# Second mixture of experts: 35 tiles written out, and a tile's transpose moved behind the down product

## The edit

The loop over groups of four tiles is gone: all 35 tiles are written out on TensorE, ScalarE and VectorE. In TensorE's `body(n)` the transpose of the rows of tile n+2 moves from the beginning to the end, behind the down product of tile n; in VectorE's the copy of these tokens moves from the beginning to the end, behind the copy of result n. The expert number is loaded once per tile and kept for the next; before, each loop iteration, and the last three tiles, began with two loads.

```diff
                 kept = None
-                for n in range(4):
-                    kept = body(n // 2, n % 2, n == 0, False, kept, (n, 0), ((n + 2) % 4, (n + 2) // 4))
-                with engine.Fori(0, (NTILE - 7) // 4) as j:
-                    kept = None
-                    for r in range(4):
-                        kept = body(2 * j + 2 + r // 2, r % 2, False, False, kept,
-                                    (r, j + 1), ((r + 2) % 4, j + 1 + (r + 2) // 4))
-                kept = None
-                for n in range(NTILE - 3, NTILE):
-                    kept = body(n // 2, n % 2, False, n == NTILE - 1, kept, (n % 4, n // 4),
+                for n in range(NTILE):
+                    kept = body(n // 2, n % 2, n == 0, n == NTILE - 1, kept, (n % 4, n // 4),
                                 ((n + 2) % 4, (n + 2) // 4))
...
@@ TensorE @@
-                    if not (isinstance(n, int) and n + 2 >= NTILE):
-                        take(i + 1, u, ahead)
                     e = expert(n) if kept is None else kept
...
                     t.then_inc(s_Y, 1)
+                    if n + 2 < NTILE:
+                        take(i + 1, u, ahead)
                     return None if last else next_e
...
@@ VectorE @@
-                    if not (isinstance(n, int) and n + 2 >= NTILE):
-                        tokens(i + 1, u)
                     if not last:
                         product(i + u, 1 - u)
...
                     v.tensor_copy(res[q][:], psY[:, 0:C]).then_inc(s_y, 1)
+                    if n + 2 < NTILE:
+                        tokens(i + 1, u)
```

## The computation

```python
def _L1_ffn_ref(x, norm_weight, router_weight, gate_up_weight, down_weight, residual_alpha):
    DIM, HID, E, TOP_K = 128, 352, 8, 2
    normed = _rmsnorm(x, norm_weight)
    probs = jax.nn.softmax(jnp.einsum('bsd,ed->bse', normed, router_weight), axis=-1)
    topk_w, topk_idx = jax.lax.top_k(probs, TOP_K)
    topk_w = topk_w / jnp.sum(topk_w, axis=-1, keepdims=True)
    combine = jnp.sum(jax.nn.one_hot(topk_idx, E) * topk_w[..., None], axis=-2)
    moe_out = jnp.zeros_like(x)
    for e in range(E):
        gu = jnp.einsum('bsd,hd->bsh', normed, gate_up_weight[e])
        gate, up = gu[..., :HID], gu[..., HID:]
        out_e = jnp.einsum('bsh,dh->bsd', jax.nn.silu(gate) * up, down_weight[e])
        moe_out = moe_out + combine[..., e, None] * out_e
    return x + jnp.clip(residual_alpha, -0.5, 2.0) * moe_out
...
x = x + jnp.tanh(g_ffn[1]) * _L1_ffn_ref(_layernorm(x), ...)
```

## Baseline

| | before |
|---|---|
| median of 3 runs | 1424.17 us (1423.62 to 1425.79) |
| profiled execution, its own time | 1425.81 us |
| its span in the trace | 1424.0 us |
| PE busy | 1174.5 us (82%) |
| DVE busy | 952.7 us (67%) |
| POOL busy | 482.6 us (34%) |
| second mixture's first transpose of rows to last result copy | 1286.9 to 1403.6 us |

### Its profile

One profiled execution on the slowest core, in us unless ns is written; L12 is line 12 of the kernel. 1 busy time (PEld: TensorE's weight loads), 2 busy tenths in 40 slices (PEclk: granted clock), 3 DMA queues, 4 the chain that ended last, 5 costly groups with the idle time before them and its releaser, 6 DMA issues. The chain is left out here.

```text
span 1424.0 us, 37656 instructions
## 1 busy us (share of the span) xinstructions
PE 1174.5 (82%) x13596; PEld 760.8 (53%) x13597; DVE 952.7 (67%) x2187; ACT 629.7 (44%) x1023; POOL 482.6 (34%) x472
## 2 busy tenths in 40 slices
PE   4898875696369969999999999999999999646873
PEld 2565653474125635666656666566666666434652
DVE  4465667321778847888878888787887878583333
ACT  2111114243215536656565665656656565522331
POOL 0000004576123233434334353343534433005662
PEclk9999996798569989999999999999999999957997
DMA  7599975596338989898898988989889886021113
GB/s 214 192 308 306 312 205 143 146 233 165 102 102 166 249 150 184 164 181 168 169 181 168 181 168 167 183 166 183 169 168 182 169 183 120 2 89 30 40 39 95
DMA packets 275677, 232.89 MB, mean 164 GB/s; under 512 B 64769, under 2 KB 260617, under 8 KB 275500
## 3 DMA queue, kind: packets, MB, share of 16 engines
q1 hardware_dynamic: 270332, 221.89, 68.6%
q0 software_dynamic: 4480, 8.01, 2.3%
q10 hardware_dynamic: 816, 2.36, 0.5%
HBM read 180.49 MB, written 51.81 MB: 163 GB/s over the span
## 5 line engine op out<-in xcount | busy, mean ns | idle before, releaser
L1498 DVE TENSOR_REDUCE at_mx<-at_psR 112x1 f32<-112x500 f32 x768 | 480.1, 671 | 33.5 <-PE at_psR L1322 6.8
L1419 ACT ACTIVATE at_prob<-at_psS 128x896 f32<-128x896 f32 (+1 forms) x384 | 352.0, 917 | 178.9 <-PE at_psS L1359 174.2
L1322 PE MATMUL at_psR<-all_kst,at_qmx 96*128 96x500 bf16 x768 | 261.9, 383 | 21.8 <-POOL at_qmx L1584 10.4
L1359 PE MATMUL at_psS<-at_qst,all_kst 120*128 120x112 bf16 (+1 forms) x3072 | 217.5, 214 | 8.7 <-DVE at_qst L1510 8.1
L1377 PE MATMUL at_psO<-at_prob,at_val 128*17 128x112 f32 x6144 | 223.2, 262 | 0.6 <-ACT at_prob L1419 0.5
L1359 PEld LDWEIGHTS at_psS<-at_qst,all_kst 120*128 120x128 bf16 (+1 forms) x3072 | 180.5, 100 | 55.2 <-issue 36.4
L1571 POOL TENSOR_TENSOR at_kparts<-at_krest,at_zeros 128x500 bf16<-128x500 f32 x90 | 112.0, 1245 | 265.7 <-DVE at_krest L1491 265.6
L1377 PEld LDWEIGHTS at_psO<-at_prob,at_val 128*17 128x17 f32 x6144 | 125.3, 96 | 120.4 <-issue 98.1
L1435 ACT COPY at_val<-at_psR 128x256 f32<-128x256 f32 (+2 forms) x224 | 73.2, 342 | 163.0 <-PE at_psR L1330 163.0
L1584 POOL TENSOR_TENSOR at_qmx<-at_qraw,at_qmask 96x896 bf16<-96x896 bf16 x32 | 60.1, 1879 | 209.7 <-DMA at_qraw<-q_parts 193.6
L1330 PEld LDWEIGHTS at_psR<-all_c_wvT,at_ctxT 128*128 128x128 f32 (+1 forms) x768 | 102.8, 189 | 38.4 <-DVE at_mx L1498 37.4
(11 more groups left out here) (264 smaller groups left out, 1497.2 us busy)
## 6 DMA issues: line engine op xcount, KB each, us to landing
all_kst<-k_parts SPq DMA_DIRECT2D x96, 375.0 KB, 6.7
k_parts<-at_kparts SPq DMA_DIRECT2D x270, 125.0 KB
vi_side<-in_ctx SPq DMA_DIRECT2D x32, 768.0 KB, 7.8
vi_ctxT<-in_ctxT SPq DMA_DIRECT2D x16, 1500.0 KB, 9.6
all_kst<-k_parts SPq DMA_DIRECT2D x96, 250.0 KB, 7.4
at_ctxT<-in_ctxT SPq DMA_DIRECT2D x32, 750.0 KB
all_kst<-k_parts SPq DMA_DIRECT2D x96, 125.0 KB, 8.1
ff_w<-in_L_w SPq DMA_DIRECT2D x32, 256.0 KB, 4.3
```

What stands on the lines that cost most here:

```text
L1322: last = nc.tensor.matmul(R[:, 0:KT], qmx[w][:, PW * p:PW * p + P], kst[w][0:SR, p, KT * i:KT * i + KT], start=True, stop=True)
L1359: last = nc.tensor.matmul(psS[0:n, j % 2, p // 4, PW * (p % 4):PW * (p % 4) + PW], kst[u][:, p, P * j:P * j + n], qst[u][:, PW * p:PW * p ...
L1419: nc.scalar.activation(prob[j % 2][0:n, :].rearrange("p (a q) -> p a q", a=2), psS[0:n, j % 2, :, 0:QW // 2], ACT.Exp).then_inc(s_exp, 1)
L1498: v.reduce_max(mx[:, i, p:p + 1], R[0:PW, 0:KT], axis=AX_X).then_inc(freed, 1)
```

## On the chip

The edit saved 0.59% of the run time.

| | before | after |
|---|---|---|
| median of 5 runs each | 1425.79 us (1423.62 to 1430.31) | 1417.78 us (1413.18 to 1419.0) |
| profiled execution, its own time | 1425.81 us | 1419.0 us |
| its span in the trace | 1424.0 us | 1417.2 us |
| PE busy | 1174.5 us | 1181.7 us |

The ratio is 0.9941 with a 95% interval of 0.9919 to 0.9963: by 1425.8 us that is 8.4 us less, between 5.3 and 11.5. The prediction was 1416 us, 1410 to 1422.

What follows compares the result with a forecast made beforehand. TensorE's order of work was taken to bound the kernel: 3.08 us a tile falling to about 2.81, 34 x 0.27 = 9.2 us less, minus 1 us for waiting tiles, so 1424.2 - 8 = 1416 us, range 1410 to 1422.

Steps and rivals of the forecast that it cites:

- The sum: Down products of the second mixture: a tile goes from 3.08 to about 2.81 us, 34 x 0.27 = 9.2 us less.
- a ring through the token copy: Down product to token copy's end 1.46 us, signal 0.06, gate weight load to next down product 1.29: 2.81 us a tile.
- The first leg: From the start of the down product to the end of the token copy: 1.46 us.
- GpSimd's floor: GpSimd's scatter and gather with their gaps need 2.65 us a tile; if the token copy hides better, this sets 1410.
- for tiles that still wait for the expert number: 1 us taken off the 9.2 us gain for tiles on TensorE whose expert number is not yet loaded.
- The strongest way to slower: Expert number's load exposed every tile, plus straight code read once: about 3.3 us a tile, 1432 us; slower had chance 0.11.
- The two gains that I told apart: Loop's edge goes (1.27 us ahead of an iteration's first transposes of hid); rows get one more tile to land.

## Looking back

### Why the prediction was right, and where it was not

The main cause: TensorE loads the number of a tile's expert into a register, in its own order of work, between the transpose of the next rows and the transposes of hid. Where that load is not done in time, TensorE stands still ahead of the transposes of hid. Between 1304 and 1396 us of the trace before, these gaps came to 15.0 us; after the change there are none between 1296 and 1390 us. The longest, about 1.3 us, stood at the loop's edge, the first tile of an iteration of four, where there were two loads; others of 0.4 to 0.6 us stood behind transposes whose rows came late or, as I read it, just in time. With the loop, the order and the four buffers kept and only the load taken out (every tile using expert 0's weights), the gaps went too, and the time from the first result copy to the last fell from 104.9 to 92.5 us; the change brought it to 94.0. Most of the gain came from writing the tiles out: alone, with the old order, that took 8.6 us off the stretch from the first transpose of rows to the last result copy, and the whole change took 10.3. With no load behind it, the loop's branch opened no gap that the trace shows, and before the change the gap was just as long, 1.27 us, at the first tile of the first iteration, which no branch back leads to.

- The sum. I said 3.08 us a tile before and 2.81 after, 34 x 0.27 = 9.2 us. Between neighbouring down products the trace shows 2.78, and from the first result copy to the last 10.9 us are gone, or 10.3 of the stretch. The kernel took 1417.8 us at the median against 1416 predicted, 0.9941 of before (0.9919 to 0.9963). The sum held.
- What sets the tile after. I named a ring through the token copy, which the change puts directly ahead of the gate product that reads it. It is there: 1.35 us from the down product to the end of the token copy, 0.14 for the signal, 1.29 back to the next down product. Two terms were off, and that they cancelled is luck. The signal was taken as 0.06, which came from no row. The first leg was taken as 1.46 from one tile at the loop's edge, where the result copy had waited 0.18 us; the next tile of the same trace has 1.36 (1311.89 to 1313.25). With the transpose of the rows and its copy put ahead of the down product, the stretch fell by another 5.0 us, to 101.1, so this ring and not TensorE's own work set the 2.78.
- GpSimd's floor. I put it at 2.65 us for a scatter and a gather. With the order of before, written out, and a fifth row buffer, scatters follow each other by 2.65 us and the tile's mean is 2.61, since the last tiles have no gather.
- The step that missed: 1 us taken off "for tiles that still wait for the expert number". No tile waits for it in the changed kernel; its waits show no "issue" ahead of the transposes of hid, so this term should have been nothing. The strongest way to slower, the load exposed at every tile, did not come about for the same reason: once the rows are there, TensorE's sequencer passes their transpose early, and the load runs while TensorE still works on earlier products. That the load is hidden in this way is read from the order of the instructions and from these runs; no row shows the load itself.
- The two gains that I told apart, the loop's edge with its branch and late gathers, were not independent. Written out alone, the stretch lost 8.6 us; with only the transpose of rows and its copy moved and the loop kept, 4.5; both, 10.3 and not 13.1. In the loop with the rows early, the edge's gap was 0.73 us and not 1.27, and the new ring holds every tile to 2.78 us. Late rows expose the load that stands behind them, but they cost on their own account too: with the tiles written out alone, the transposes of rows waited 4.8 us for them where they had waited 2.1 before, beside 6.1 us of gaps ahead of the transposes of hid; a fifth row buffer brought this to 0.2 and 3.6.

The runs put one exposed load, with the register work on its number, at about 0.58 us: behind a transpose that waited for its rows, the next instructions came after 0.74 us with the load and after 0.16 without it. The Trainium skill, in "DMA: Bandwidth & Descriptors", section "Latency and other measured facts", gives a floor of about 600 ns for a `tensor_load`. If the kernel's load of the expert number is one, which no row names, the runs come close to it.

The stretch begins at 1286.9 us in the trace before and at 1290.5 in the trace after, 3.6 us apart and ahead of the changed lines. In the other five traces, two of them of kernels that keep the loop, it begins between 1289.3 and 1293.3. I take the 3.6 us for the spread between executions and for no effect of the change; one trace of each kernel can't show more, and the measured gain of 5.3 to 11.5 us has room for either reading.

What stays open: how a written-out kernel with no loads and the rows early would run, and how the kernel before would run with each load put ahead of the transpose of rows; neither was tried. Nor do the runs separate the load from the register work on its number, or show why the two loads at the loop's edge are exposed in full (1.39 us of delay, where two loads at 0.58 us make 1.16). And the kernels with the better order or a fifth buffer are compared with the changed one by their stretches in one trace each; their intervals against the kernel before (0.9896, 0.9866 to 0.9927, with the token copy in front; 0.9883, 0.9828 to 0.9938, with five buffers) overlap slightly with its own.

### What to carry to other kernels

Here a register load in TensorE's stream opened no gap where the rows were early, and cost about 0.58 us behind a transpose that had waited for its rows. So keep such a load from standing right behind a wait that tends to be late, and look for it where a gap is put down to "issue" behind such a wait. When an instruction is moved to give its input more time, follow its output as well: here the move gave the gather a tile more and gave a part of it back as a ring of 2.78 us through the token copy, where a fifth buffer for gathered rows bought the same slack without that ring: the stretch took 98.9 us instead of 106.1.

### What the runs showed of the hardware that was not expected

- A loop's branch on TensorE, with no register load behind it, opened no gap: five of the six times that it branched back, the transpose of rows that follows came 0.66 to 0.67 us behind the start of the down product, as inside an iteration, and the transposes of hid 0.18 to 0.22 us behind that. The sixth time, the transpose of rows waited 0.16 us for its rows.
- Writing out 35 tiles did not slow TensorE down: with a fifth row buffer, straight code that is run once has many tiles of 2.42 us, what the shortest tiles inside the loop took before, and the changed kernel repeats 2.78 us tile after tile.
